# FP4 feed-forward layers of an eight-core block: from two-tile halves to single tiles

### What is the reference?

```python
def fp4_quant_dequant(x):                    # _GRID 0 .5 1 1.5 2 3 4 6
    xb = x.reshape(shape[:-1] + (shape[-1] // BLOCK, BLOCK))
    scale = jnp.max(jnp.abs(xb), axis=-1, keepdims=True) / 6.0
    scale = jnp.maximum(scale, jnp.float32(1e-12))
    idx = jnp.searchsorted(_MID, jnp.abs(xb / scale))
    return (_GRID[idx] * jnp.sign(xb / scale) * scale).reshape(shape)

gate = fp4_linear(x, w_gate)                 # fp4_linear quantises both operands
y = fp4_linear(x, w_up)                      # 128 -> 352
h = jax.nn.silu(gate) * y
return fp4_linear(h, w_down)                 # 352 -> 128

x = x + 0.5 * _L1_ffn_ref(_layernorm(x), ...)      # FFN r=0, 512 tokens
x = x + _L1_attn_ref(_layernorm(x), ...)
x = x + 0.5 * _L1_ffn_ref(_layernorm(x), ...)      # FFN r=1, 256 tokens of this core
```

### What was edited?

- The quantisation of x takes another form: VectorE scales with the sign turned, ScalarE takes the magnitude (`Abs`), and VectorE does sum, rounding and rescaling. The two halves of x are interleaved on VectorE; half 0 is ahead, and the steps of half 1 stand between its own.
- The products and the silu go tile by tile, gate before up. h is multiplied, scaled and rounded by VectorE for all tiles, in interleaved pairs of tiles (r = 0: tiles 0 and 1, then 2 and 3). GpSimd no longer rounds; it does only the last product (rounded value times block scale) of all tiles but the last one of each FFN, which VectorE does.
- TensorE transposes both tiles of a pair before the pair's down products. In the second FFN VectorE evacuates the last transposition. Warming products are placed and counted anew.
- The residual is added per pair and then per tile in the first FFN, with the statistics of the next layer norm after each.

The diff, cut: lines taken out of the four `fp4_` functions are left out, as they stand above.

```diff
--- before.py
+++ after.py
@@ -53,6 +53,16 @@
         ins.then_inc(self.sem, 1)
         self.n += 1
         self.e.wait_ge(self.sem, self.n)
+    def put(self, ins):
+        ins.then_inc(self.sem, 1)
+        self.n += 1
+        return self.n
+    def till(self, value):
+        self.e.wait_ge(self.sem, value)
 def build(nc, a, out):
@@ -177,12 +187,15 @@
...
@@ -243,7 +257,7 @@
             return last
         def ln_stats(e, ch, l, src, tiles):
-            if l not in (1, 3):
+            if l not in (1, 3, 4):
                 ln_tiles(e, src, range(tiles)).then_inc(s_st, 1)
             e.wait_ge(s_st, l + 1)
             for t in range(tiles):
@@ -291,7 +305,7 @@
-        WARM_LN, WARM_COPY, WARM_TOP8, WARM_QUANT, WARM_H, WARM_STEP = 3, 4, 5, (22, 14), (28, 10), 3
+        WARM_LN, WARM_COPY, WARM_TOP8, WARM_QUANT, WARM_H, WARM_STEP = 3, 4, 5, (20, 13), (7, 12, 21), 3
...
+        FT = (TB, TO)
         CLAMP = 1.25 * 2.0 ** 22
...
+        NB4 = I4 // BLK
+        GATE_BANK, UP_BANK, DOWN_BANK = (2, 3, 0, 1), (4, 5, 6, 7), ((2, 2, 3, 0), (6, 7))
+        def f_tile(r, k):
+            return TB * r + k
+        def x_pair(r, p):
+            nt = FT[r] // 2
+            v = xn[:, nt * p:nt * p + nt, :].rearrange("p t d -> p (t d)")
+            n = nt * D
+            return v, [w[:, p, 0:n] for w in (q_xs, q_e, q_m)], [w[:, p, 0:n // BLK] for w in (q_sc, q_ri)]
+        def h_buffer(buf, k):
+            n = buf.shape[2] // 2
+            return buf[:, k // 2, k % 2 * n:(k % 2 + 1) * n]
+        def h_product(k):
+            return PS[:, UP_BANK[k], 0:I4]
+        def h_gate(k):
+            return PS[:, GATE_BANK[k], 0:I4]
+        def h_t_buffer(k):
+            return f_hT[:, k // 2, k % 2, :, :].rearrange("p c m -> p (c m)")
+        def h_t_bank(k):
+            return 4 + k % 2
+        def on_pool(r, k):
+            return k < FT[r] - 1
+        def pool_tiles(r, k):
+            return (FT[0] - 1) * r + k + 1
         def fp4_pe(e, r):
...
+            nt = FT[r] // 2
+            def x_t(p):
                 n = 2 * r + p
                 e.wait_ge(s_qx, n + 1)
...
+                if r == 0:
+                    at(e, s_fxT, n)
                 for k in range(nt):
...
+                    last = e.transpose(PS[:, p * r, k * P:(k + 1) * P], xn[:, nt * p + k, :], ident[:, :])
                 last.then_inc(s_fxt, 1)
...
+            def product(k, half):
+                e.wait_ge(s_fxT, 2 * r + k // nt + 1)
+                e.matmul((h_gate, h_product)[half](k), xT[:, k * P:(k + 1) * P], wgu[:, half * I4:(half + 1) * I4],
+                         start=True, stop=True).then_inc((s_ga, s_up)[half], 1)
+            def h_t(k):
+                i = f_tile(r, k)
+                if on_pool(r, k):
+                    e.wait_ge(s_qhp, pool_tiles(r, k))
+                else:
+                    e.wait_ge(s_qhd, r + 1)
+                at(e, s_hqT, i - 1)
+                for c in range(3):
+                    last = e.transpose(PS[:, h_t_bank(k), c * P:(c + 1) * P], h_buffer(f_hq4, k)[:, c * P:(c + 1) * P], ident[:, :])
+                last.then_inc(s_tph, 1)
+            def down(k):
+                if (r, k) == (1, 1):
+                    e.wait_ge(s_hqL, 1)
+                else:
+                    e.wait_ge(s_hqT, f_tile(r, k) + 1)
+                bank = DOWN_BANK[r][k]
+                cols = k * P if r == 0 and k == 1 else 0
+                for c in range(3):
+                    last = e.matmul(PS[:, bank, cols:cols + D], f_hT[:, k // 2, k % 2, c, :], wd[:, c, :],
+                                    start=(c == 0), stop=(c == 2), skip_group_check=True)
                 last.then_inc(s_dn, 1)
             keep_warm(e, 6, WARM_QUANT[r])
...
+            x_t(0)
+            keep_warm(e, 6, 2)
+            product(0, 0)
+            product(0, 1)
+            x_t(1)
+            for k in range(1, FT[r]):
+                product(k, 0)
+                product(k, 1)
+            if r == 0:
+                e.wait_ge(s_hx, f_tile(r, 0) + 1)
+                keep_warm(e, h_t_bank(0), WARM_H[0])
+                h_t(0)
+                e.wait_ge(s_hx, f_tile(r, 1) + 1)
+                keep_warm(e, h_t_bank(1), 2)
+                h_t(1)
+                down(0)
+                down(1)
+                keep_warm(e, h_t_bank(0), WARM_H[1])
+                h_t(2)
+                h_t(3)
+                down(2)
+                down(3)
+            else:
+                keep_warm(e, 1, WARM_H[2])
+                h_t(0)
+                h_t(1)
+                down(0)
+                down(1)
         def fp4_act(e, r, l):
...
+            nt = FT[r] // 2
+            ln_act(e, l, FT[r])
+            def x_magnitude(p):
+                xs, mag, t = x_pair(r, p)[1]
+                e.wait_ge(s_xx, 2 * r + p + 1)
+                e.activation(mag, xs, ACT.Abs, scale=2.0 ** 22 - 2.0).then_inc(s_xa, 1)
+            def x_t(p):
+                e.wait_ge(s_fxt, 2 * r + p + 1)
+                e.activation(xT[:, nt * p * P:nt * (p + 1) * P], PS[:, p * r, 0:nt * P], ACT.Copy).then_inc(s_fxT, 1)
+            def silu(k):
+                e.wait_ge(s_ga, f_tile(r, k) + 1)
+                e.activation(h_buffer(f_sg4, k), h_gate(k), ACT.Silu).then_inc(s_sg, 1)
+            def magnitude(k):
+                e.wait_ge(s_hx, f_tile(r, k) + 1)
+                e.activation(h_gate(k), h_buffer(q_xs, k), ACT.Abs, scale=2.0 ** 22 - 2.0).then_inc(s_ha, 1)
+            def h_t(k):
+                e.wait_ge(s_tph, f_tile(r, k) + 1)
+                e.activation(h_t_buffer(k), PS[:, h_t_bank(k), 0:I4P], ACT.Copy).then_inc(s_hqT, 1)
+            x_magnitude(0)
+            x_magnitude(1)
+            x_t(0)
             if r == 0:
+                silu(0)
+                x_t(1)
+                silu(1)
+                magnitude(0)
+                silu(2)
+                magnitude(1)
+                silu(3)
+                h_t(0)
+                h_t(1)
+                magnitude(2)
+                magnitude(3)
+                h_t(2)
+                h_t(3)
                 ln_table(e, 4)
+            else:
+                silu(0)
+                x_t(1)
+                silu(1)
+                magnitude(0)
+                magnitude(1)
+                h_t(0)
         def fp4_dve(e, ch, r, l, src_x):
...
+            nt = FT[r] // 2
+            def x_apply(p):
+                ln_apply(e, src_x, range(nt * p, nt * p + nt))
+            def x_max(p):
+                v, bufs, (sc, ri) = x_pair(r, p)
+                e.wait_ge(s_xn, XN_BEFORE[l] + nt * (p + 1))
+                return ch.put(e.tensor_reduce(sc, blocks(v), AX.X, ALU.max, apply_absolute_value=True))
+            def x_clamp(p, maxima):
+                sc = x_pair(r, p)[2][0]
+                ch.till(maxima)
+                return ch.put(e.tensor_scalar(sc, sc, 1.0 / 6.0, 1e-12, ALU.mult, ALU.max))
+            def x_inverse(p, clamped):
+                sc, ri = x_pair(r, p)[2]
+                ch.till(clamped)
+                return ch.put(e.reciprocal(ri, sc))
+            def x_scaled(p, inverse):
+                v, (xs, mag, t), (sc, ri) = x_pair(r, p)
+                ch.till(inverse)
+                e.scalar_tensor_tensor(blocks(xs), blocks(v), 2.0 ** -22 - 1.0, bc(ri, ri.shape[-1]), ALU.mult, ALU.mult).then_inc(s_xx, 1)
+            def x_sum(p):
+                xs, mag, t = x_pair(r, p)[1]
+                e.wait_ge(s_xx, 2 * r + p + 1)
+                e.wait_ge(s_xa, 2 * r + p + 1)
+                return ch.put(e.scalar_tensor_tensor(t, mag, CLAMP, xs, ALU.max, ALU.add))
+            def x_round(p, total):
+                xs, mag, t = x_pair(r, p)[1]
+                ch.till(total)
+                return ch.put(e.scalar_tensor_tensor(xs, mag, CLAMP, t, ALU.max, ALU.subtract))
+            def x_done(p, rounded):
+                v, (xs, mag, t), (sc, ri) = x_pair(r, p)
+                ch.till(rounded)
+                e.tensor_tensor(blocks(v), blocks(xs), bc(sc, sc.shape[-1]), ALU.mult).then_inc(s_qx, 1)
+            def h_prod(k):
+                i = f_tile(r, k)
+                e.wait_ge(s_sg, i + 1)
+                e.wait_ge(s_up, i + 1)
+                e.tensor_tensor(h_product(k), h_buffer(f_sg4, k), h_product(k), ALU.mult).then_inc(s_hm, 1)
+            def h_scales(k):
+                return h_buffer(q_sc, k), h_buffer(q_ri, k)
+            def h_max(k):
+                e.wait_ge(s_hm, f_tile(r, k) + 1)
+                return ch.put(e.tensor_reduce(h_scales(k)[0], blocks(h_product(k)), AX.X, ALU.max, apply_absolute_value=True))
+            def h_clamp(k, maxima):
+                sc = h_scales(k)[0]
+                ch.till(maxima)
+                return ch.put(e.tensor_scalar(sc, sc, 1.0 / 6.0, 1e-12, ALU.mult, ALU.max))
+            def h_inverse(k, clamped):
+                sc, ri = h_scales(k)
+                ch.till(clamped)
+                return ch.put(e.reciprocal(ri, sc))
```

(171 more changed lines are left out.)

### What did one profiled run look like?

The page is one execution under the profiler, slowest core; times in us unless marked ns, Lnnn a source line. Parts: engine busy times, 40 slices in busy tenths (PEclk is TensorE's granted clock), DMA queues, the critical chain, the costliest instruction groups (busy, mean ns, idle before and its releaser), DMA issues.

```text
span 319.4 us, 6537 instructions; the slowest of 8 cores (315.8 to 319.4 us)
## 1 busy us (share of the span) xinstructions
PE 283.0 (89%) x2343; PEld 198.7 (62%) x2343; DVE 208.5 (65%) x624; ACT 192.3 (60%) x426; POOL 71.9 (23%) x78
## 2 busy tenths in 40 slices
PE   4855687799899999999999998999989899998974
PEld 2621356674566666667576765758869677765754
DVE  3492472448786868677654425885897468777694
ACT  4430992447897696978796865301422567999511
POOL 6000000026463451635231010001005023300012
PEclk9995759699999999999999999999999899999999
DMA  7999999701873558678499999920200000000000
GB/s 204 327 320 361 325 343 305 236 1 62 136 181 100 116 116 217 155 189 193 159 192 357 327 325 332 342 74 2 84 1 2 1 0 2 0 2 4 0 2 16
DMA packets 15526, 48.80 MB, mean 153 GB/s; under 512 B 2214, under 2 KB 5606, under 8 KB 11526
## 3 DMA queue, kind: packets, MB, share of 16 engines
q1 hardware_dynamic: 15302, 48.26, 51.4%
q10 hardware_dynamic: 192, 0.12, 0.2%
HBM read 37.23 MB, written 0.13 MB: 117 GB/s over the span
## 4 chain that ended last, share of the span: by engine, by line
PE 61%; DVE 13%; DMA 10%; SPq 7%; issue 4%; ACT 2%; POOL 1%; POOLq 0%; DVEq 0%
PE PS L911 12%; DMA W<-in_w 10%; PE PS L928 10%; PE PS L275 6%; SPq L1433 5%; PE PS L863 4%; PE PS L864 4%; PE PS L884 4%; PE PS L958 3%; PE PS L326 2%; PE PS L306 2%; PE PS L1046 2%; PE PS L654 1%; PE PS L943 1%; SPq L1429 1%
## 5 line engine op out<-in xcount | busy, mean ns | idle before, releaser
L1070 ACT ACTIVATE scr<-SS,nmax 128x512 f32<-128x512 f32 (+1 forms) x96 | 65.5, 684 | 8.1 <-DVE nmax L1201 8.0
L911 PE MATMUL PS<-ident,scr 128*128 128x128 f32 x352 | 55.2, 276 | 0.8 <-DVE PT L819 0.6
L911 PEld LDWEIGHTS PS<-ident,scr 128*128 128x128 f32 x352 | 41.1, 140 | 23.3 <-issue 17.5
L275 PE MATMUL PS<-ident 128*128 128x128 f32 x338 | 47.3, 292 | 3.2 <-DVEq L221 1.7
L275 PEld LDWEIGHTS PS<-ident 128*128 128x128 f32 x338 | 44.4, 206 | 6.6 <-DVEq L221 2.1
L1201 DVE CUSTOM_DVE_ANT_0 SS<-PS,W 128x512 f32<-128x512 f32 x64 | 43.4, 678 | 0.9 <-PE PS L857 0.7
L1181 DVE RECIPROCAL rsum<-sums 128x1 f32<-128x1 f32 x96 | 15.3, 161 | 28.2 <-PE PS L864 14.7
L326 PE MATMUL PS<-W,hTm 128*8 128x128 f32 x512 | 18.6, 300 | 7.0 <-DMA W<-in_w 6.6
L306 PE MATMUL PS<-W,mTm 128*8 128x256 f32 x256 | 17.7, 425 | 7.4 <-DMA W<-in_w 6.6
L821 ACT ACTIVATE PT_even<-PS 128x512 f32<-128x512 f32 x32 | 18.9, 592 | 8.8 <-PE PS L911 8.7
L821 ACT ACTIVATE PT_odd<-PS 128x512 f32<-128x512 f32 x32 | 19.0, 592 | 8.6 <-PE PS L911 8.6
(11 more groups left out here) (242 smaller groups left out, 555.7 us busy)
## 6 DMA issues: line engine op xcount, KB each, us to landing
W<-in_w SPq DMA_DIRECT2D x31, 1024.0 KB, 15.2
KH_odd<-gat SPq DMA_DIRECT2D x16, 128.0 KB, 3.0
KL_odd<-low_bits SPq DMA_DIRECT2D x16, 128.0 KB, 3.6
wqkv<-in_wqkv SPq DMA_DIRECT2D x1, 1536.0 KB, 24.9
KH_even<-gat SPq DMA_DIRECT2D x12, 128.0 KB, 3.0
KL_even<-low_bits SPq DMA_DIRECT2D x12, 128.0 KB, 3.5
W<-in_w SPq DMA_DIRECT2D x2, 512.0 KB, 33.8
QS_odd<-scr SPq DMA_DIRECT2D x8, 128.0 KB, 3.9
```

Source lines behind the costliest of these rows:

```text
L275: e.matmul(PS[:, bank, 0:P], ident[:, :], ident[:, :], start=True, stop=True)
L911: last = e.transpose(PS[:, 2 + u % 2, k * P:(k + 1) * P], PP[:, u % 4, k * P:(k + 1) * P], ident[:, :])
L1070: e.activation(PP[:, u % 4, 0:wd_], scaled(U)[:, 0:wd_], ACT.Exp, bias=nmax[:, u % 4:u % 4 + 1], scale=-1.0, accum_out=sums[:, u % 4:u % 4 ...
```

### What were the times without the change?

| | us |
|---|---|
| median of 3 runs | 321.39 (320.85 to 322.15) |
| the profiled execution, its own time | 321.08 |
| its span on the slowest core (core 3) | 319.4 |
| first FFN (TensorE's warming starts to last residual) | 225.5 to 249.7 |
| second FFN (the same) | 300.1 to 317.3 |

### What happened to the run time?

Run time went down by 0.85%.

The changed kernel takes 318.76 us (318.49 to 319.13) against 321.28 us for the kernel before, measured beside it: ratio 0.9915, 95% interval 0.9896 to 0.9934, so 2.1 to 3.3 us less. The profile of the slowest core (core 1) spans 317.0 us; the slowest core before (core 3) spanned 319.4.

What follows compares the result with a forecast made beforehand. VectorE was taken to set the pace in both FFNs. Gains of 1.3 and 0.8 us sum to 2.1, less 0.2 for semaphore gaps: likeliest 319.5 us, range 317.9 to 321.8.

Steps and rivals of the forecast that it cites:

- half 0 of x ready 1.1 us later, half 1 ready 1.5 us earlier, h begins 0.6 us sooner: First FFN: interleaved x makes half 0 ready 1.1 us later, half 1 1.5 earlier; first h product 233.6 instead of 234.2.
- h takes 3.2 to 3.4 us per tile on VectorE and ends 1.5 us later than before: First FFN: VectorE rounds all h, 3.2 to 3.4 us per tile with gaps, until about 247.0 instead of 245.5.
- what follows h is shorter: First FFN: last two tiles' down products end near 248.6, not 249.2; aggregation near 249.4 instead of 250.77, about 1.3 us gained.
- the second FFN gains 0.8 us: Last FFN: final residual near 316.3 instead of 317.05 to 317.34, about 0.8 us more gained.
- the clock as the way to the other side: TensorE's idle stretches drop the FFN clock to 1.2 GHz into attention; some 3 us lost, about 322.3 us; chance slower 0.12.

### Why was the prediction right, and which of its terms were off?

The forecast was faster, 319.5 us in 317.9 to 321.8; the kernel took 318.76 against 321.28.

**Main cause.** The quantisation of x ends sooner on VectorE (interleaved halves, magnitude on ScalarE), and the products, silu and h behind it are taken up tile by tile, so that the sooner end is used. The two FFNs became 1.47 and 0.58 us shorter, 2.05 us in all. With the x part undone in the changed kernel the FFNs took 25.26 and 16.69 us, almost the 25.43 and 16.67 of before: everything else in the change together was worth 0.15 us at most (the attention stage behind took 0.26 us more in that run, for a cause not found). With the x part alone on the old kernel the first FFN took 25.74 us, longer than before, since VectorE then waited 2.15 us for the products and silu of two tiles. That it is the tile-by-tile products which let the shorter x stream through is read from this wait; no run has just the two parts and nothing else of the change, and other parts, below, are needed too.

**Step: half 0 of x ready 1.1 us later, half 1 ready 1.5 us earlier, h begins 0.6 us sooner.** The signs were right. Measured were 0.52 later, 1.89 earlier and 0.85 sooner. I had laid full gaps between steps; steps that do not depend on each other start closer together. What the prediction did not see is that half 1 of x holds back tile 1 too, though that tile lies in half 0, because half 1's transpositions stand ahead of tile 1's products in TensorE's list. With the x part undone, the second h product began 1.29 us later, where the first began 0.85 later, and that 1.29 is what the stage lost.

**Step: h takes 3.2 to 3.4 us per tile on VectorE and ends 1.5 us later than before.** This term was mis-sized. The last rescaling came 0.31 us later: 20.52 against 20.21 us after the aggregation. Four tiles took 12.48 us, 3.12 each, which is the bare sum of the passes that the forecast listed (five of 0.53, and 0.18 and 0.29 us); the gaps it added on top were not there. With the same steps tile after tile they took 15.77 us, so interleaving is worth 3.3 us on VectorE and 2.77 us in the stage. Without it the change would have been a loss of 1.3 us in the first FFN. That all rounding of h lies on VectorE pays too: with GpSimd rounding the first two tiles of the changed kernel again, the first FFN took 25.54 us, 1.58 more, some 0.35 of it from a lower clock, as GpSimd delivered the second tile late and ScalarE's list holds the next magnitude behind that tile's evacuation.

**Step: what follows h is shorter.** The forecast put the aggregation 2.4 us behind the last rescaling; it came 3.44 us behind it, against 5.22 before. So this tail was sized too short by 1.0 us and the end of h set too late by 1.1, and the two errors cancelled: the sum said 1.3 us for the first FFN, and 1.47 was measured. That it came so near is luck. The statistics slipped between the residuals are 0.66 us of the shorter tail, shown by putting them back (24.62 us).

**Step: the second FFN gains 0.8 us.** Measured 0.58. Both of its tiles now become ready together, the last h 0.87 us sooner than before (13.05 against 13.92 us after the aggregation), and the tail behind it is 0.28 us longer. The two rescalings, on core 3 before and core 1 after:

```profile
314.25 0.34 DVE L733 TENSOR_TENSOR f_hq<-PS,q_sc 128x176 f32<-128x176 f32 x1
...
311.46 0.53 DVE L825 TENSOR_TENSOR f_hq<-PS,q_sc 128x352 f32<-128x352 f32 x1
```

Transposing both tiles ahead of the down products is needed for that: with the old order in the changed kernel this FFN took 17.33 us, 1.24 more, and would have ended later than before.

**Step: the clock as the way to the other side.** The forecast feared two idle stretches of 2.5 to 3 us on TensorE, a fall to 1.2 GHz and some 3 us lost. It did not happen in the changed kernel: TensorE's longest wait in the first FFN was 1.53 us. From 238 to 256 us, through that wait and into the attention stage, the granted clock was 1.00, and attention took 48.44 to 48.47 us on all cores. The 0.72 in 250 to 256 us before, on which the forecast leaned, belonged to one core alone, the slowest of that profile, whose attention took 49.90 us where the seven others took 48.44 to 48.47. The danger is real, though the falls of this kind cost less than 3 us. With GpSimd rounding again, TensorE was busy 0.99 of 4 us on one core and then ran at 0.50; such a fall cost 0.35 us at each of two places. With the x part alone on the old kernel, six cores fell in the second FFN and needed 1.0 to 1.3 us more than the two that did not. The Trainium skill, page "TensorE: Matmul & The Clock Gate", section "What's actually happening", says that the lower level is the resting state and activity lifts it. The falls named here agree: each followed a stretch in which TensorE had waits. But not every such stretch brought one: TensorE was busy 1.80 of 3.20 us in the changed kernel, and seven cores of the kernel before went through the same schedule as the eighth, at 1.00.

**What stays open.** The stages give 2.05 us, the timing 2.5 (2.1 to 3.3). In the two profiles the last residuals of the slowest cores lie 2.32 us apart: 2.06 from the two FFNs and 1.45 from the fall of the clock on core 3 before, less 1.19, since the first FFN began later on core 1 after (226.53 against 225.34). But core 6 before ended only 0.17 us ahead of core 3 without any fall, so the fall explains at most that much. The rest was not traced; the first FFN's start lies anywhere from 223.2 to 226.6 us, before and after. Nor is it settled what rounding by GpSimd would cost with ScalarE's magnitude of the third tile ahead of the second tile's evacuation, or with VectorE's TENSOR_SCALAR kept clear of GpSimd's passes.

### What carries over to other kernels?

Where one engine works a long list in order, a shorter step reaches the end only if what it feeds can start on the smaller piece: change the granularity of producer and consumers together, and look in the consumer's list for what stands ahead of the piece that is ready. When work is moved onto the bounding engine, interleave two independent chains; here that decided between a gain of 1.47 us and a loss of 1.3. Measure stages between marks that occur once, core by core: here they repeated to 0.03 us, where whole executions of the kernel before ranged from 320.85 to 322.15. And a wait beside the suspect is not yet its price: follow the chain to what ended last.

### What did the runs show of the hardware?

- With GpSimd rounding part of h, VectorE's TENSOR_SCALAR on fp32 in SBUF waited for the end of a running GpSimd TENSOR_TENSOR: 0.34 us became 0.82, 0.28 became 0.97, 0.17 became 0.77. VectorE's TENSOR_TENSOR and TENSOR_REDUCE on PSUM operands stayed at 0.52 us beside the same passes.
- On VectorE, a 128x352 fp32 step of 0.52 us started 0.56 us after one that it depended on, and 0.44 us after one that it did not.
- In the kernel before, a core whose granted clock was 0.72 over 6 us took 1.45 us longer for its attention stage than the seven others. Transposing three 128x128 blocks took 0.90 us after a fall of the clock and 0.55 before one.
